# Layer 2 of a decoder kernel: weights spread an expert sooner, adds moved between POOL, DVE and PE

**Profile.** The page is one execution under the profiler, slowest core; times in us unless marked ns, Lnnn a source line. Parts: engine busy times, 40 slices in busy tenths (PEclk is TensorE's granted clock), DMA queues, the critical chain, the costliest instruction groups (busy, mean ns, idle before and its releaser), DMA issues.

```text
span 318.5 us, 4611 instructions; the slowest of 8 cores (313.0 to 318.5 us)
## 1 busy us (share of the span) xinstructions
PE 283.9 (89%) x1713; PEld 170.3 (53%) x1716; DVE 171.3 (54%) x368; ACT 153.5 (48%) x292; POOL 66.0 (21%) x114
## 2 busy tenths in 40 slices
PE   5879999999997879999988899987888799898987
PEld 2347887655535433433435568943454365455785
DVE  0755555285677477978842197346541307523452
ACT  1642644457543484764660555445853464523522
POOL 1600075923669911131300000000000000000000
PEclk9897999999999999999995999999999999999999
DMA  6998000000000014000000280000000000000000
GB/s 143 299 340 292 4 2 2 1 0 2 0 0 0 1 33 131 22 0 3 0 2 0 79 343 1 2 0 0 2 1 0 2 0 0 3 0 2 0 0 10
DMA packets 3222, 13.71 MB, mean 43 GB/s; under 512 B 768, under 2 KB 1280, under 8 KB 2816
## 3 DMA queue, kind: packets, MB, share of 16 engines
q1 hardware_dynamic: 3200, 13.42, 13.0%
HBM read 12.96 MB, written 0.46 MB: 42 GB/s over the span
## 4 chain that ended last, share of the span: by engine, by line
PE 56%; DVE 18%; ACT 11%; issue 7%; POOL 3%; DMA 3%; SPq 1%; DVEq 0%; ACTq 0%; POOLq 0%
PE psum L850 5%; PE psum L218 4%; PE psum L1569 4%; PE psum L786 4%; PE psum L1029 3%; DMA w_sb<-in_weights 3%; POOL big L1152 3%; PE psum L230 3%; PE psum L799 3%; ACT squares L243 2%; PE psum L1516 2%; PE psum L2312 2%; PE psum L1532 2%; PE psum L1538 2%; PE psum L940 2%
## 5 line engine op out<-in xcount | busy, mean ns | idle before, releaser
L218 PE MATMUL psum<-ident 128*128 128x512 bf16 x195 | 53.4, 382 | 0.5 <-DVE wide_out L1607 0.5
L1029 PE MATMUL psum<-x_pad,w_sb 128*128 128x512 f32 x64 | 29.3, 598 | 0.5 <-DVE big L1101 0.5
L1648 DVE TENSOR_REDUCE negmax<-psum 128x2 f32<-128x1024 f32 (+3 forms) x32 | 25.4, 820 | 6.9 <-PE psum L1521 6.7
L218 PEld LDWEIGHTS psum<-ident 128*128 128x128 bf16 x195 | 18.7, 99 | 17.3 <-issue 2.6
L896 DVE TENSOR_REDUCE smax<-psum 128x4 f32<-128x308 f32 x28 | 13.2, 472 | 14.3 <-PE psum L786 14.3
L850 PE MATMUL psum<-vals,probT 128*128 128x27 f32 (+7 forms) x148 | 20.4, 276 | 0.0
L786 PE MATMUL psum<-kheads,qT 128*128 128x308 f32 (+1 forms) x72 | 19.1, 384 | 0.4
L850 PEld LDWEIGHTS psum<-vals,probT 128*128 128x128 f32 (+1 forms) x148 | 18.4, 191 | 1.9 <-issue 1.8
L1029 PEld LDWEIGHTS psum<-x_pad,w_sb 128*128 128x128 f32 x64 | 11.4, 190 | 13.2 <-issue 8.6
L1152 POOL TENSOR_TENSOR big<-big 128x512 f32<-128x512 f32 x10 | 14.4, 1457 | 17.7 <-DVE big L1128 17.7
L868 ACT ACTIVATE probT<-psum 128x640 f32<-128x640 f32 (+1 forms) x18 | 10.9, 607 | 14.5 <-PE psum L799 14.4
(11 more groups left out here) (396 smaller groups left out, 574.5 us busy)
## 6 DMA issues: line engine op xcount, KB each, us to landing
w_sb<-in_weights SPq DMA_DIRECT2D x1, 3264.0 KB, 13.1
w_sb<-in_weights SPq DMA_DIRECT2D x1, 2048.0 KB, 17.5
w_sb<-in_weights SPq DMA_DIRECT2D x1, 1104.0 KB, 21.1
w_sb<-in_weights SPq DMA_DIRECT2D x1, 896.0 KB, 9.7
w_sb<-in_weights SPq DMA_DIRECT2D x1, 832.0 KB, 22.4
w_sb<-in_weights SPq DMA_DIRECT2D x1, 720.0 KB, 23.6
w_sb<-in_weights SPq DMA_DIRECT2D x1, 704.0 KB, 11.8
ints_sb<-in_ints SPq DMA_DIRECT2D x1, 512.0 KB, 11.4
```

What stands on the lines that cost most here:

```text
L218: nc.tensor.matmul(bank[b].rearrange("p (n c) -> p n c", n=4), ident16[:, :], ident16[:, :].unsqueeze(1).broadcast_to([P, 4, P]), start=Tr ...
L1029: nc.tensor.matmul(bank[n], w("l0f_w1", 512 * e + P * blk, 512 * e + P * blk + P), x_all, start=True, stop=True)\
L1648: ins = nc.vector.tensor_reduce(negmax2[n % 2][:, i, :], round_banks("max", step)[:, :, at:at + l1a_len(i)], X, ALU.max, negate=True)
```

**Starting point.**

| what | value |
| --- | --- |
| time, median of 3 runs | 319.08 us (318.5 to 319.22) |
| time of the profiled execution | 320.26 us |
| its span on the slowest core | 318.5 us |
| spans of all 8 cores | 313.0 to 318.5 us |
| mean granted TensorE clock, core 0 / core 7 | 0.979 / 1.000 |
| PE busy | 283.9 us (89%) |
| DVE busy | 171.3 us (54%) |
| ACT busy | 153.5 us (48%) |
| POOL busy | 66.0 us (21%) |
| layer 2 products on PE (line 1029) | 63.9 to 96.0 us of the span |

**Reference program.**

```python
def _L0_ffn_ref(x, Wg, W1, b1, Wo, bo):     # x: 512 tokens a core in the kernel, D = 128
    gate_scores = jax.nn.softmax(jnp.einsum('btd,ed->bte', x, Wg), axis=-1)
    topk_val, topk_idx = jax.lax.top_k(gate_scores, 2)
    topk_val = topk_val / (topk_val.sum(axis=-1, keepdims=True) + 1e-9)
    comb = (jax.nn.one_hot(topk_idx, E) * topk_val[..., None]).sum(axis=-2)
    out = jnp.zeros_like(x)
    for e in range(8):
        h = jnp.einsum('btd,hd->bth', x, W1[e]) + b1[e]     # 512 hidden values
        a, b = jnp.split(h, 2, axis=-1)
        g = a * jax.nn.sigmoid(b)                           # 256 gated values
        out = out + (jnp.einsum('bth,dh->btd', g, Wo) + bo) * comb[..., e:e + 1]
    return out
...
x = _layernorm(x + _L0_ffn_ref(x, ...))
```

**Patch.**

- The weights of an expert e from 2 to 6 are now spread during its own hidden products (after the second or the third block), and ACT copies them right behind the sigmoids of expert e; the last expert's are spread behind the first of its blocks. Before, an expert's weights were spread behind all blocks of the next one.
- DVE weights an expert directly behind its gates. Before, the gates of the next expert came in between.
- POOL adds experts 1 to 4 to `l0f_sum`; DVE adds experts 5 and 6. Before, POOL added 1 to 5, and 6 and 7 were added to each other.
- The last expert's weights are multiplied into its sigmoids, ahead of its gates, and PE multiplies the gates by the output matrix directly. Its blocks are made in the order 0, 2, 1, 3.
- The scales of a later layer (`l1f_weights_dve`) are still computed on DVE behind the weighting of expert 4.

The diff:

```diff
--- before.py
+++ after.py
@@ -1011,6 +1011,11 @@
 
         L0F_BLOCKS = (2, 0, 3, 1)
 
+        L0F_ORDER = (range(4), (0, 2, 1, 3))
+
+        def l0f_hidden_count(e, n):
+            return 4 * e + L0F_ORDER[e == E0 - 1].index(n) + 1
+
         SPREADS = [0, E0] + list(range(1, E0))
 
         def l0f_pe(pe):
@@ -1023,7 +1028,14 @@
             mm.then_inc(sig("l0f_logits"), 1)
             loaded(pe, "l0f_w1")
             for e in range(E0):
-                for n, blk in enumerate(L0F_BLOCKS):
+                for place, n in enumerate(L0F_ORDER[e == E0 - 1]):
+                    if e == E0 - 1 and place == 1:
+                        l0f_spread_pe(pe, E0)
+                    if e == 2 and place == 2:
+                        l0f_spread_pe(pe, 2)
+                    if 2 <= e < E0 - 1 and place == 3:
+                        l0f_spread_pe(pe, e + 1)
+                    blk = L0F_BLOCKS[n]
                     if e >= 1:
                         pe.wait_ge(sig("l0f_gated" if n % 2 else "l0f_sigmoid"), 2 * (e - 1) + n // 2 + 1)
                     nc.tensor.matmul(bank[n], w("l0f_w1", 512 * e + P * blk, 512 * e + P * blk + P), x_all, start=True, stop=True)\
@@ -1032,25 +1044,23 @@
                     pe.wait_ge(sig("l0f_router"), 2)
                     for n in range(2):
                         l0f_spread_pe(pe, n)
-                elif e >= 2:
-                    l0f_spread_pe(pe, e)
                 if e == 4:
                     l1f_weights_pe(pe)
-            l0f_spread_pe(pe, E0)
-
-            pe.wait_ge(sig("l0f_summed"), 2 * (E0 - 3))
             for st in batch:
                 nc.tensor.matmul(st.acc, centre, st.x, start=True, stop=False)
             pe.wait_ge(sig("l1a_constants"), 4 + 2 * len(PRODUCTS))
             for st in batch:
-                for j in range(2):
-                    nc.tensor.matmul(st.acc, centred_w("l0f_out", j), l0f_sum[:, j, st.col:st.col + W], start=False, stop=False)
                 nc.tensor.matmul(st.acc, l0f_bias, comb_sum_all[:, st.col:st.col + W], start=False, stop=False)
             for j in range(2):
 
-                pe.wait_ge(sig("l0f_weighted"), 2 * E0 + 2 * j)
+                pe.wait_ge(sig("l0f_summed"), 2 * (E0 - 3) + j + 1)
                 for st in batch:
-                    mm = nc.tensor.matmul(st.acc, centred_w("l0f_out", j), gated[E0 % 2][:, j, st.col:st.col + W], start=False, stop=j == 1)
+                    nc.tensor.matmul(st.acc, centred_w("l0f_out", j), l0f_sum[:, j, st.col:st.col + W], start=False, stop=False)
+            for j in range(2):
+
+                pe.wait_ge(sig("l0f_gated"), 2 * (E0 - 1) + j + 1)
+                for st in batch:
+                    mm = nc.tensor.matmul(st.acc, centred_w("l0f_out", j), gated[(E0 - 1) % 2][:, j, st.col:st.col + W], start=False, stop=j == 1)
                     if j == 1:
                         mm.then_inc(sig("branch_" + st.name), 1)
             tail_pe(pe, 2)
@@ -1072,34 +1082,52 @@
         def l0f_act(act):
             act.wait_ge(sig("l0f_router"), 1)
             nc.scalar.activation(logits[:, :, 0:E0], logits[:, :, 0:E0], ACT.Exp).then_inc(sig("l0f_exp"), 1)
-            for e in range(E0 + 1):
-                if e < E0:
-                    for j in range(2):
-                        act.wait_ge(sig("l0f_hidden"), 4 * e + 2 * j + 1)
-                        if e >= 2:
-                            act.wait_ge(sig("l0f_gated"), 2 * (e - 2) + j + 1)
-                        nc.scalar.activation(gate_sig[e % 2][:, j, :], bank[2 * j], ACT.Sigmoid,
-                                             bias=vec("l0f_b%d" % (4 * e + L0F_BLOCKS[2 * j]))).then_inc(sig("l0f_sigmoid"), 1)
+            for e in range(E0):
+                for j in range(2):
+                    if e == E0 - 1 and j == 1:
+                        l0f_spread_act(act, E0)
+                    if e == 2 and j == 1:
+                        l0f_spread_act(act, 2)
+                    act.wait_ge(sig("l0f_hidden"), l0f_hidden_count(e, 2 * j))
+                    if e >= 2:
+                        act.wait_ge(sig("l0f_gated"), 2 * (e - 2) + j + 1)
+                    nc.scalar.activation(gate_sig[e % 2][:, j, :], bank[2 * j], ACT.Sigmoid,
+                                         bias=vec("l0f_b%d" % (4 * e + L0F_BLOCKS[2 * j]))).then_inc(sig("l0f_sigmoid"), 1)
                 if e == 1:
                     for n in range(2):
                         l0f_spread_act(act, n)
-                elif e >= 2:
-                    l0f_spread_act(act, e)
+                elif 2 <= e < E0 - 1:
+                    l0f_spread_act(act, e + 1)
                 if e == 2:
                     l1f_weights_act(act)
             norm_table()
             tail_act(act, 2)
 
-        def l0f_gate_dve(dve, e):
+        def l0f_gate_dve(dve, e, j):
+            dve.wait_ge(sig("l0f_hidden"), l0f_hidden_count(e, 2 * j + 1))
+            if e < E0 - 1:
+                dve.wait_ge(sig("l0f_sigmoid"), 2 * e + j + 1)
+            else:
+                dve.wait_ge(sig("l0f_weighted"), 2 * e + j + 1)
+            if e >= 2:
+                dve.wait_ge(sig("l0f_weighted"), 2 * (e - 2) + j + 1)
+            if e >= 3:
+                dve.wait_ge(sig("l0f_summed"), 2 * (e - 3) + j + 1)
+            nc.vector.scalar_tensor_tensor(gated[e % 2][:, j, :], bank[2 * j + 1], vec("l0f_b%d" % (4 * e + L0F_BLOCKS[2 * j + 1])),
+                                           gate_sig[e % 2][:, j, :], ALU.add, ALU.mult).then_inc(sig("l0f_gated"), 1)
+
+        def l0f_weight_dve(dve, e):
+            dve.wait_ge(sig("l0f_comb_kept"), SPREADS.index(e) + 1)
             for j in range(2):
-                dve.wait_ge(sig("l0f_hidden"), 4 * e + 2 * j + 2)
-                dve.wait_ge(sig("l0f_sigmoid"), 2 * e + j + 1)
-                if e >= 2:
-                    dve.wait_ge(sig("l0f_weighted"), 2 * (e - 2) + j + 1)
-                if e >= 3:
-                    dve.wait_ge(sig("l0f_summed"), 2 * (e - 3) + j + 1)
-                nc.vector.scalar_tensor_tensor(gated[e % 2][:, j, :], bank[2 * j + 1], vec("l0f_b%d" % (4 * e + L0F_BLOCKS[2 * j + 1])),
-                                               gate_sig[e % 2][:, j, :], ALU.add, ALU.mult).then_inc(sig("l0f_gated"), 1)
+                dve.wait_ge(sig("l0f_gated"), 2 * e + j + 1)
+                nc.vector.tensor_tensor(l0f_sum[:, j, :] if e == 0 else gated[e % 2][:, j, :], gated[e % 2][:, j, :], comb_all[e % 2],
+                                        ALU.mult).then_inc(sig("l0f_weighted"), 1)
+
+        def l0f_add(eng, issuer, e, j):
+            eng.wait_ge(sig("l0f_weighted"), 2 * e + j + 1)
+            if e >= 2:
+                eng.wait_ge(sig("l0f_summed"), 2 * (E0 - 4) if e == E0 - 3 else 2 * (e - 2) + j + 1)
+            issuer.tensor_tensor(l0f_sum[:, j, :], l0f_sum[:, j, :], gated[e % 2][:, j, :], ALU.add).then_inc(sig("l0f_summed"), 1)
 
         def l0f_dve(dve):
             lg = bank[5][:, 0:NT * E0].rearrange("p (t e) -> p t e", e=E0)
@@ -1111,29 +1139,36 @@
             chain(dve, "dve", nc.vector.reciprocal(tok2[:, :], tok1[:, :]))
             chain(dve, "dve", nc.vector.tensor_tensor(logits[:, :, 0:E0], logits[:, :, 0:E0], over_experts(tok2, NT, E0), ALU.mult))
             loaded(dve, "l0f_before")
-            router_rank_dve(dve, "l0f", NT, E0, 2, logits[:, :, 0:E0], lambda eng: l0f_gate_dve(eng, 0))
+            router_rank_dve(dve, "l0f", NT, E0, 2, logits[:, :, 0:E0], lambda eng: [l0f_gate_dve(eng, 0, j) for j in range(2)])
             chain(dve, "dve", nc.vector.tensor_scalar(tok2[:, :], tok1[:, :], 1e-9, None, ALU.add))
             chain(dve, "dve", nc.vector.reciprocal(tok2[:, :], tok2[:, :]))
             chain(dve, "dve", nc.vector.tensor_tensor(comb[:, :, 0:E0], comb[:, :, 0:E0], over_experts(tok2, NT, E0), ALU.mult))
             nc.vector.tensor_reduce(comb_sum[:, :], comb[:, :, 0:E0], X, ALU.add).then_inc(sig("l0f_router"), 1)
-            for e in range(E0 + 1):
-                if 1 <= e < E0:
-                    l0f_gate_dve(dve, e)
-                if e >= 1:
-
-                    k = e - 1
-                    dve.wait_ge(sig("l0f_comb_kept"), SPREADS.index(k) + 1)
-                    for j in range(2):
-                        dve.wait_ge(sig("l0f_gated"), 2 * k + j + 1)
-                        nc.vector.tensor_tensor(l0f_sum[:, j, :] if k == 0 else gated[k % 2][:, j, :], gated[k % 2][:, j, :], comb_all[k % 2],
-                                                ALU.mult).then_inc(sig("l0f_weighted"), 1)
-                        if k == E0 - 1:
-
-                            dve.wait_ge(sig("l0f_weighted"), 2 * k + 1 + 2 * j)
-                            before = gated[E0 % 2][:, j, :]
-                            nc.vector.tensor_tensor(before, before, gated[k % 2][:, j, :], ALU.add).then_inc(sig("l0f_weighted"), 1)
-                if e == 5:
+            for j in range(2):
+                l0f_gate_dve(dve, 1, j)
+            l0f_weight_dve(dve, 0)
 ```

(28 more changed lines are left out.)

**Predicted.** PE, then a DVE and POOL loop, bound the stage before; changed, DVE's row of 11 us less overlap ends near 99.6 us. PE's last product starts there instead of 103.72, 4.1 us off: 315.0 us, range 313.2 to 317.2.

**Outcome.** Run time went down by 1.1%.

| | before | changed |
| --- | --- | --- |
| median | 318.79 us (317.96 to 319.22, 4 runs) | 315.44 us (314.05 to 315.85, 4 runs) |
| ratio | | 0.989, 95% interval 0.9851 to 0.9929 |
| span of the profiled execution | 318.5 us | 312.3 us |
| median span of cores 0 to 3 / 4 to 7 | 315.8 / 315.5 us | 311.7 / 311.3 us |
| stage time, on each of the 8 cores | 40.5 to 40.6 us | 36.6 to 36.7 us |

The kernel is 3.35 us faster. "Stage time" is from the first hidden product on PE to the first square of the norm behind layer 2. It differs by no more than 0.1 us among cores, while whole spans differ by 2.7 to 5.5 us within one execution, so it is the sharper measure here. It fell by 3.9 us.

What follows compares the result with a forecast made beforehand.

Steps and rivals of the forecast that it cites:

- a loop over DVE and POOL: Later part of the stage before: period of 4.44 us between POOL adds; with the change, experts 5 to 7 run at PE's pace.
- the hidden products end 1.1 us sooner: End of PE's hidden products in the layer: about 1.1 us sooner, near 94.7 us.
- one unbroken row of DVE: From expert 5's weighting, about 89.0 us, DVE works without slack until the last gate ends near 99.6 us.
- the forecast of 6 us or more: DVE's row at the end: gain if its eight multiplications and adds keep 0.68 us each.
- The eight multiplications and adds of that row: DVE's row at the end: 1.0 us taken for each, beside POOL's scaling work, which starts some 8 us sooner.
- The last half of the last product: PE's last product in the layer: starts as DVE's last gate ends, near 99.6 us instead of 103.72.
- 4.1 us was forecast: Time off the path at the layer's end, as PE's last product starts near 99.6 us instead of 103.72.
- the stage's gain passes to the end whole: Everything behind this layer waits for its output, so it shifts by the whole 4.1 us.
- The way to a slower end: Shifted stages cost the slowest core another 5.5 us clock loss: kernel ends at 320.5 us; chance of slower overall 0.05.

**Why the prediction was right on the sum, and wrong on what bounds the end.**

The main cause of the measured 3.35 us (315.44 us against 318.79) is that the gates no longer wait for POOL's adds. In the kernel before, DVE's gates waited 6.0 us for those adds and PE behind them; in the changed kernel they wait for no add. With a third buffer for the gated values in the kernel before, and nothing else, 2.6 of the stage's 3.9 us were gone. Most of the rest is that the weights of the last experts are spread and multiplied in earlier, so that fewer operations stand behind the last hidden product: with the earlier spreads and the weighting behind an expert's own gates, but the old end, 3.6 of 3.9 were gone (stage 37.0 us; 36.7 changed; 40.6 before). The new end brought 0.3 us in the new loop and nothing in the old one (40.6 us). How the 1.0 us between the third buffer (38.0) and the new loop with the old end (37.0) divides between the earlier spreads and the earlier weighting stays open.

- That the later part of the stage was bound by a loop over DVE and POOL, and that the loop then runs at the pace of PE, was right. Periods were 4.44 us before and 3.87 us after.
- That the hidden products end 1.1 us sooner failed as it was put. From the first product to the start of the last took 31.3 us against 31.5. PE now runs the spreads of the last two experts ahead of the last product instead of behind it. If the point is taken behind all spreads, it is 31.9 us against 32.9, so 1.0 us: the size was right and the place wrong.
- That one unbroken row of DVE sets the end is the step that failed. PE never stood idle in the changed stage: behind the last hidden product it has 5.2 us of its own to do (residual, bias, sum, gates). When POOL took two adds off DVE's row, the stage stayed at 36.7 us. The last gate ended at 99.62 us, and PE came to the products of that gate only at 100.41. For the same reason the forecast of 6 us or more, for operations of 0.68 us each, could not have come true: a shorter row gains nothing behind a busy PE.
- The eight multiplications and adds of that row were priced at 1.0 us each; they took 1.09, 0.68, 1.69, 1.28 and 2.10 us in five groups, together 6.84 us or 0.86 each.
- That the sum came out close is in part luck. The row was to begin at about 89.0 us, 25.1 us behind the first hidden product, and to take 10.6 us. It began 1.0 us later (90.44 us, 26.1 behind) and took 9.2 us, so it ended 0.4 us earlier than forecast. The last half of the last product was to start as the row ends; it started 0.8 us later, when PE had done its own work. The errors nearly cancel, which is why 4.1 us was forecast and 3.9 us came, by another path.
- That the stage's gain passes to the end whole was right: from the first square to the end it took 211.3 to 214.0 us before and 211.1 to 213.9 us after. The median spans of both groups of four cores in the profiled executions fell by 4.1 and 4.2 us, and the median time by 3.35 us.
- The way to a slower end, a further loss of clock on the slowest core, did not show. The mean granted clock lay at 0.984 to 1.000 in the changed kernel's profile and at 0.979 to 1.000 before; in the stage it was 1.00 in both. The 5.5 us between the slowest and the quickest core before are no loss in this stage, which took 40.5 to 40.6 us on every core: 2.8 us lay ahead of its first product and 2.7 us behind its first square.

**What to carry to other kernels.**

If a producer writes a double buffer whose last reader is a slow engine, count the whole loop: reader, next write, the work queued behind that write, reader again. Here, moving the slow reader's start ahead of the next expert's gates freed the loop as a third buffer did: hidden products and spreads together took 31.9 us with either, against 32.9 before. When two rows of work end within a microsecond of each other, take something out of one before calling it the bound.

**What the runs showed of the hardware.**

A multiplication on DVE with both inputs in SBUF takes 0.68 us beside an idle POOL. In the changed kernel three of them started while an add of POOL was under way, and they took 1.67, 1.64 and 1.28 us. They did not slow down in proportion: each ended 0.55 us after that add did. The longest started at 77.71 us, the add ended at 78.83 us, and the multiplication ended at 79.38 us. The next multiplication started at 79.31 us and took 0.68 us, although POOL's next add started at 79.46 us, within it; that add took 1.66 us, and the one behind it 1.26 us. Gates, whose large input comes from PSUM, kept 0.73 to 0.75 us throughout. The two of the first pair are these (duration ns min/median/max, first and last start):

```profile
L1123 DVE TENSOR_TENSOR big<-big x2: 679/1176/1673, 77.7 to 79.3; 128x512 f32<-128x512 f32 x2
```

The Trainium skill, "SBUF — State Buffer", section "Who interferes with whom", says that a DVE instruction with two SBUF inputs contends with a GpSimd instruction that reads SBUF, and that the second to issue fully blocks until the first finishes. For POOL's adds this trace agrees: 1.67 us for the multiplication that started second, 0.68 us for the one that started first. For POOL's scaling instructions it agrees in part only: a multiplication of the last expert's sigmoids that started at 97.21 us beside one of them took 1.09 us and ended at 98.30 us, while the scaling instruction ran until 99.08 us. As the trace's spans on POOL are rough, this is a sign that the rule does not hold there and no proof.

In the kernel before, a pair of multiplications in the loop took 1.28 us, since POOL stood idle until the first of them fed it. In the changed kernel the pairs at 77.7, 81.2 and 85.1 us took 2.27, 2.24 and 1.88 us. The change thus slows DVE by 0.6 to 1.0 us per pair there, and it costs nothing, because the loop is bound by PE's 3.87 us.
